# Graph 2 of a GNN kernel: a wait at every second gather, and the experts' second layer stored by pairs

## What was changed

Two things are changed. GpSimd waits, from the fourth block on and at every second gather of a block, until c - 47 sums are done, where c is the number of the chunk to be gathered; before, it waited from the fifth block on at gathers 4, 8 and 12 of a block, until c - 57 were done. The experts' second layer writes two tiles of 128 tokens side by side into one PSUM bank, and VectorE adds the bias to both in one instruction (one tile where a group has only one). PSUM banks 4 and 7 alternate by pairs then, no longer by tiles.

```diff
         downs = {}
         for bi, (_, gi) in enumerate(blk):
-            for j in range(groups[gi][1]):
-                downs[(bi, j)] = len(downs)
...
+            for j in range(0, groups[gi][1], 2):
+                downs[(bi, j // 2)] = len(downs)
...
+        def pair_end(bi, j):
+            return j % 2 == 1 or groups[blk[bi][1]][1] == 1
...
                 for k in range(W2):
                     c = i * W2 + k
-                    if r >= 4 and k and k % 4 == 0:
-                        g.wait_ge(m["p_sm"], W2 * (r - 4) + 7 + k)
+                    if r >= 3 and k and k % 2 == 0:
+                        g.wait_ge(m["p_sm"], W2 * (r - 3) + 1 + k)
                     g.indirect_dma_start(out=Gt2[s][:, k, :], out_offset=None, in_=g2.table,
                                          in_offset=bass.IndirectOffsetOnAxis(ap=g2.idx[:, c:c + 1], axis=0)).then_inc(m["l_g"][s], 16)
...
-                n, w = downs[(bi, j)], ei % 2
-                b = (4, 7)[n % 2]
-                if n >= 2:
+                n, w = downs[(bi, j // 2)], ei % 2
+                b, o = (4, 7)[n % 2], D * (j % 2)
+                if n >= 2 and j % 2 == 0:
                     pe.wait_ge(v_y, n - 1)
                 for f in range(4):
                     if j == 0:
                         pe.wait_ge(a_gel, 4 * bi + f + 1)
-                    t = pe.matmul(pbank[b][:, 0:D], hh[:, bi % 2, f, j * 128:j * 128 + 128], W2s[:, w, f, :], start=f == 0, stop=f == 3)
-                t.then_inc(p_dn, 1)
+                    t = pe.matmul(pbank[b][:, o:o + D], hh[:, bi % 2, f, j * 128:j * 128 + 128], W2s[:, w, f, :], start=f == 0, stop=f == 3)
+                if pair_end(bi, j):
+                    t.then_inc(p_dn, 1)
...
-                v.tensor_tensor(Yb[sl][:, j % 2, :], pbank[(4, 7)[n % 2]][:, 0:D], b2B[:, ei, :], ALU.add).then_inc(v_y, 1)
+                v.tensor_tensor(Yb[sl][:, 0:k, :], pbank[(4, 7)[n % 2]][:, 0:k * D].rearrange("p (t d) -> p t d", t=k),
+                                b2B[:, ei, :].unsqueeze(1).broadcast_to([128, k, D]), ALU.add).then_inc(v_y, 1)
```

More of the change, by code:

```diff
@@ L438, in build @@
         for bi, (_, gi) in enumerate(blk):
-            for j in range(groups[gi][1]):
-                downs[(bi, j)] = len(downs)
[L441 to L449, removed]
+            for j in range(0, groups[gi][1], 2):
+                downs[(bi, j // 2)] = len(downs)
+        last_down = {bi: downs[(bi, (groups[gi][1] - 1) // 2)] for bi, (_, gi) in enumerate(blk)}
+        def pair_end(bi, j):
+            return j % 2 == 1 or groups[blk[bi][1]][1] == 1
+        y_end = [16 * len(range(k, len(downs), NYB)) for k in range(NYB)]
         def sp_tile_map(sp, q, made, value, lt, ll):
@@ L472, in sp_ffn @@
                 _, bi, j = op
-                n = downs[(bi, j)]
-                if n in stores:
+                n = downs[(bi, j // 2)]
+                if pair_end(bi, j):
                     ei, gi = blk[bi]
                     t0, nt = groups[gi]
-                    ti, k, sl = t0 + j, (1 if nt == 1 else 2), stores[n]
+                    ti, k, sl = t0 + j, (1 if nt == 1 else 2), n % NYB
                     sp.wait_ge(v_y, n + 1)
@@ L2350, in v_ffn @@
                 _, bi, j = op
-                ei = blk[bi][0]
-                n = downs[(bi, j)]
-                sl = slot_of[n] % NYB
+                if not pair_end(bi, j):
+                    return
+                ei, k = blk[bi][0], j % 2 + 1
+                n = downs[(bi, j // 2)]
+                sl = n % NYB
                 v.wait_ge(p_dn, n + 1)
-                if slot_of[n] >= NYB:
-                    v.wait_ge(l_y[sl], 16 * (slot_of[n] // NYB))
-                v.tensor_tensor(Yb[sl][:, j % 2, :], pbank[(4, 7)[n % 2]][:, 0:D], b2B[:, ei, :], ALU.add).then_inc(v_y, 1)
+                if n >= NYB:
+                    v.wait_ge(l_y[sl], 16 * (n // NYB))
+                v.tensor_tensor(Yb[sl][:, 0:k, :], pbank[(4, 7)[n % 2]][:, 0:k * D].rearrange("p (t d) -> p t d", t=k),
+                                b2B[:, ei, :].unsqueeze(1).broadcast_to([128, k, D]), ALU.add).then_inc(v_y, 1)
         def v_edges2(v, m, lo, hi, base, fill, tag):
```

## The computation

```python
x = x + gnn(layernorm(x))    # graph 1: 6250 nodes, 100000 edges, 8 heads of 32
x = x + ffn(layernorm(x))    # graph 2 and the experts
# ffn: x has 6250 rows of D = 256 here; 4 experts, top 2
h = (x @ W_gat)                                   # 16 columns: 4 heads x 4 experts
src, dst = edges plus self loops                  # graph 2
e = leaky_relu(a_src[src] + a_dst[dst], 0.2)
alpha = softmax of e over the edges of one dst
scores = mean over heads of layernorm(segment_sum(h[src] * alpha) + b_gat)
w = softmax(top_k(scores, 2))
for ei in range(4):
    hh = gelu(x @ W1[ei] + b1[ei])                # 256 -> 512
    out += g[ei] * (hh @ W2[ei] + b2[ei])         # 512 -> 256: the second layer
```

## The kernel as it stood

| what | value |
|---|---|
| time, median of 3 runs | 2470.12 us (2468.04 to 2472.64) |
| profiled execution: its own time, and its span | 2471.38 us, 2469.6 us |
| PE busy | 2063.3 us (84%) |
| DVE busy | 1916.9 us (78%) |
| POOL busy | 1642.9 us (67%) |
| ACT busy | 859.0 us (35%) |
| graph 2's gathers (L679), first to last start | 1508.3 to 2350.4 us |

### Profiler output for the unedited kernel

How to read it: one execution, slowest core, us unless ns; L and a number is a source line. 1 busy time by engine, 2 the same in 40 slices (tenths; PEclk the granted TensorE clock), 3 DMA queues, 4 the chain that set the end, 5 groups by cost and what they waited for, 6 DMA issues and landing times.

```text
span 2469.6 us, 39044 instructions
## 1 busy us (share of the span) xinstructions
PE 2063.3 (84%) x10816; PEld 1308.7 (53%) x10816; DVE 1916.9 (78%) x5403; ACT 859.0 (35%) x2046; POOL 1642.9 (67%) x1778
## 2 busy tenths in 40 slices
PE   0967877689999989999976787999999899999916
PEld 0634444455655545555644455666555555555615
DVE  7588999899999999999986983565655555555557
ACT  6531111123333323333312664444433344343313
POOL 0456777777777767777775554777777777777700
PEclk9987999799999989999988787999999999999958
DMA  5344444444444444444447001333333323223259
GB/s 165 104 129 110 124 123 121 127 123 123 118 122 116 122 110 117 115 121 117 119 117 197 3 7 34 76 80 88 69 73 69 84 69 69 71 69 69 61 187 347
DMA packets 159492, 263.19 MB, mean 107 GB/s; under 512 B 42246, under 2 KB 81988, under 8 KB 159268
## 3 DMA queue, kind: packets, MB, share of 16 engines
q0 software_dynamic: 61376, 124.22, 21.9%
q1 hardware_dynamic: 97892, 136.33, 17.3%
HBM read 219.59 MB, written 40.84 MB: 105 GB/s over the span
## 4 chain that ended last, share of the span: by engine, by line
PE 51%; DVE 22%; issue 13%; POOL 8%; DMA 2%; DVEq 2%; ACT 1%; SPq 0%; ACTq 0%
PE pb L1301 10%; PE pb L1218 9%; PE pb L1204 9%; PE pb L1189 8%; PE pb L1317 3%; POOL tab L679 3%; PE pb L1181 2%; DVE big L1574 2%; POOL early L679 2%; DVE x_sb L2285 2%; PE pb L1096 2%; PE pb L1190 2%; POOL dl L679 1%; DVE x_sb L2194 1%; DVEq L1562 1%
## 5 line engine op out<-in xcount | busy, mean ns | idle before, releaser
L745 POOL DMA_INDIRECT Gb<-table,idx x560 | 601.9, 1075 | 231.8 <-issue 153.8
L1218 PE MATMUL pb<-Gb,early 128*128 128x256 f32 x1568 | 395.7, 396 | 48.7 <-DVE idx L2357 48.5
L1204 PE MATMUL pb<-big,Gb 128*128 128x512 f32 (+1 forms) x832 | 413.6, 612 | 9.9 <-DVE acc L1732 8.7
L1301 PE MATMUL pb<-Gb,Sall 128*128 128x264 f32 x1120 | 372.8, 433 | 42.6 <-DVE big L1574 42.3
L2285 DVE TENSOR_SCALAR x_sb<-iota,x_sb 128x610 bf16<-128x610 f16 x1024 | 408.1, 440 | 0.0
L1218 PEld LDWEIGHTS pb<-Gb,early 128*128 128x128 f32 x1568 | 288.7, 194 | 136.6 <-DVE idx L2357 64.2
L1189 PE MATMUL pb<-x_sb 128*128 128x512 bf16 x1024 | 348.7, 380 | 4.7 <-DVE x_sb L2285 3.1
L745 POOL DMA_INDIRECT early<-table,idx x272 | 287.6, 1058 | 88.4 <-issue 76.5
L823 ACT ACTIVATE x_sb<-pb 128x512 f16<-128x512 f32 x256 | 152.8, 597 | 398.8 <-PE pb L1181 398.8
L679 POOL DMA_INDIRECT dl<-table,idx x224 | 221.1, 987 | 86.5 <-issue 82.6
L833 ACT ACTIVATE early<-pb,b1c 128x512 f32<-128x512 f32 (+1 forms) x208 | 137.8, 662 | 397.1 <-PE pb L1204 396.6
(11 more groups left out here) (455 smaller groups left out, 3374.5 us busy)
## 6 DMA issues: line engine op xcount, KB each, us to landing
Sall<-dlT SPq DMA_DIRECT2D x186, 256.0 KB, 3.5
Y<-idx SPq DMA_DIRECT2D x96, 256.0 KB
big<-Y SPq DMA_DIRECT2D x16, 1024.0 KB, 11.1
x_sb<-in_x_dram SPq DMA_DIRECT2D x8, 1536.0 KB, 16.4
Gb<-table,idx POOLq DMA_INDIRECT x560
early<-table,idx POOLq DMA_INDIRECT x480
out_dram<-x_sb SPq DMA_DIRECT2D x24, 256.0 KB
Gb<-in_L_ffn_W_dram SPq DMA_DIRECT2D x8, 512.0 KB, 6.2
```

The source lines that it names most:

```text
L745: g.indirect_dma_start(out=G1[i % 3][:, k, :], out_offset=None, in_=g1.table, in_offset=bass.IndirectOffsetOnAxis(ap=g1.idx[:, c:c + 1], a ...
L1204: t = pe.matmul(pbank[b][:, 0:nt * 128], W1s[:, w, k, f * 128:f * 128 + 128], xT[:, t0:t0 + nt, k * 128:k * 128 + 128], start=k == 0, stop ...
L1218: t = pe.matmul(pbank[b][:, 0:D], hh[:, bi % 2, f, j * 128:j * 128 + 128], W2s[:, w, f, :], start=f == 0, stop=f == 3)
L1301: t = pe.matmul(sbank[m % 3][:, 0:g1.R], S1[:, i % 2, k, :], G1[(i - 2) % 3][:, k, :], start=first, stop=last)
```

## A guess before measuring

The prediction took the kernel, where the change acts, to be bound by GpSimd issuing gathers. Terms of 0 us for the waits and 0 to -2 us for the paired add gave 2470.1 - 1 = 2469 us, range 2460 to 2478.

## Timing with the edit

About level: a run takes 0.24% more time than it did.

The kernel took 2476.14 us (median of 30 runs, 2472.41 to 2479.81), against 2470.16 us for the kernel before in the same sessions (30 runs, 2465.32 to 2476.74). The ratio is 1.0024, 95% interval 1.0018 to 1.0029: about 6 us slower. The profiled execution after took 2476.64 us, with a span of 2474.8 us.

A forecast was written before the change was run, and what follows sets the result against it.

The forecast's parts named there:

- GpSimd's gathers set the end of graph 2: Graph 2: GpSimd issuing 656 gathers, 1.29 us each, bounds the kernel where the change acts; the sums never hold it.
- The work after the last gather's start: After graph 2's last gather: the work was claimed unchanged by the paired add.
- The added waits are met when reached and cost nothing: GpSimd's new waits from the fourth block on: already met when reached, 0.305 us like other gaps; term 0 us.
- The paired add spares VectorE time: Experts' second layer: 100 adds replace 196, 0.69 us for 512 columns against 0.420 for 256; VectorE spared 15 us.
- TensorE would be spared part of its 47.2 us of waiting: TensorE's waits for the experts' adds, 47.2 us: the paired add was to spare part of them.
- Neither is on the path while GpSimd issues without a pause: Time spared on VectorE and TensorE by the paired add lies off the path; term 0 to -2 us.
- Faster is possible if fewer vector instructions disturb the gathers: Graph 2's gathers that take up to 1.45 us: fewer vector instructions might disturb them; chance of faster 0.24.
- The strongest way to slower, 2478 us: About 160 added waits cost GpSimd 0.05 us each, or hold it early while it leads; chance of slower 0.18.

## Looking back

### Why the prediction was wrong: GpSimd's pace was not its own

The forecast was 2469 us, a microsecond under the kernel before; the measured 2476.14 us lies within the stated range of 2460 to 2478, but on the other side of the kernel before. The main cause: graph 2 is paced by GpSimd's 656 gathers, and a gather that starts while VectorE makes one-hots (the 0/1 matrices with which TensorE sums the chunks; two inputs in SBUF) is held: it ends 0.82 us after the one-hot does, where 0.944 us is its whole length otherwise. Merging the experts' bias adds by pairs moved VectorE's one-hots against the gathers, so that more of them were met, and longer. With the tiles paired and GpSimd's waits left as they were the kernel took 2474.20 us against 2468.72, and the gathers' busy time rose from 643.3 to 649.2 us; with each one-hot replaced by a reduction of the same length with one input in SBUF, which holds no gather, pairs took 2456.40 us and single tiles 2455.98.

Point by point:

- **GpSimd's gathers set the end of graph 2: right.** They run without a pause from about 1509 to 2357 us, and the whole loss is in that stretch: 848.3 us after, 842.1 before. The work after the last gather's start was forecast unchanged and took 117.5 us where it took 119.2.
- **The added waits are met when reached and cost nothing: right as far as it can be measured.** Gaps ended by the sums last 0.305 us, like the others. With the new waits and single tiles the kernel took 2470.56 us, ratio 1.0006 (0.9997 to 1.0015); with single tiles and no such wait at all 2469.32 us, ratio 0.9999 (0.9989 to 1.0009).
- **The paired add spares VectorE time: right.** An add of 512 columns takes 0.68 us against 2 x 0.42; the forecast said 0.69, and 15 us in all, where the adds fell from 82.5 to 67.7 us. That TensorE would be spared part of its 47.2 us of waiting did not come: those waits fell to 9.7 us, and its waits for the reduction of the sums rose from 19.3 to 58.1.
- **"Neither is on the path while GpSimd issues without a pause", so 0 to -2 us: wrong, and this is the step that failed.** The forecast priced VectorE's shorter adds at nothing or a gain, because VectorE was off the path. It took the length of a gather for GpSimd's own. In its place the runs showed 5.5 us of loss with the tiles paired and the old waits, through longer gathers (5.9 us more in sum). The profile before had the sign against it: a median of 0.944 us beside a longest of 1.457. The 105 gathers over 1.0 us take 23.5 us more than as many of 0.944 us would, and none begun with VectorE idle took over 1.03 us. Of that, 11.5 us belonged to 56 gathers started in one-hots; it was 17.7 us on 71 with the tiles paired and the old waits, and 16.1 us on 67 with the whole change.
- **"Faster is possible if fewer vector instructions disturb the gathers": the mechanism was seen, its sign was not.** The add that was merged disturbs no gather: 63 gathers started in it at a mean of 0.942 us; one of its inputs is in PSUM. Taking time from it removes no disturbance; it only moves the instructions that do disturb.
- **The strongest way to slower, 2478 us, gave nearly the right time for wrong reasons:** it named a cost per wait or GpSimd held early, and neither was seen.

Why the pairs' timing is worse than that of single tiles can be said only in part. In 32 of the 41 blocks before, and in 35 after, VectorE stops about 6 us until the last gather of a block has landed. It starts again 1.0 to 1.2 us after a gather's start in 18 blocks before, 21 after, and 30 with pairs and the old waits. Its one-hots may so fall at much the same phase in many blocks, and a small change of what stands before them is repeated; this is argued, not shown. From the kernel before to the whole change, the lengthening on the first one-hot of a block rose from 1.8 to 3.9 us, and on the last from 0.2 to 3.7, while on the third it fell from 3.9 to 2.6. But a delay of 0.55 us added after the scores, with single tiles, raised the gathers' time by only 2.4 us and the kernel's by 1.5 (ratio 1.0006, 0.9997 to 1.0015). That the direction of such a move could be forecast is not shown.

Open too: the whole change is 0.24% slower than the kernel before, and the pairs with the old waits 0.18%. The difference fits the 0.06% of the new waits with single tiles, but neither is clear of no difference. In the one profile of the whole change the gathers begun with VectorE idle take 0.9464 us, and 0.9445 to 0.9455 in the other four with true one-hots and nothing added; one execution of each does not show whether the waits do that.

The Trainium skill, "SBUF — State Buffer", section "Who interferes with whom", states that a VectorE instruction with two SBUF inputs contends with a GpSimd instruction that reads SBUF, and one with at most one SBUF input, outside its two-port modes, does not. The trace agrees in both halves for these instructions: 1.149 us for gathers begun in one-hots, 0.942 in adds from PSUM, 0.941 in the reduction with one SBUF input that replaced the one-hots in one run. The page infers that a `tensor_tensor`, which takes only the read side of the shared ports, leaves the making of descriptors alone. Here a gather, an indirect DMA whose indices lie in SBUF, is delayed by one, and the measurement decides; whether by its index read or by its descriptors no run here shows. One instruction with one large SBUF input, the making of the transposed one-hots, holds gathers too; no run here shows in which mode it works.

### What to carry to other kernels

When an engine that issues gathers sets the pace, look at the spread of its instruction's length, not only at its median and its gaps: here the part above the minimum belonged to another engine. Sort the gathers by what VectorE does at their start before costing a change of VectorE "off the path". In this kernel a stand-in of the same length with one SBUF input in place of the one-hots took 14 us off the time; it was not tried here in a form that still computes the one-hots.

### What the runs showed of the hardware

How long a gather is held follows from when the one-hot ends. Over the five profiled executions with true one-hots and no added instruction (the kernel before, the whole change, the pairs with the old waits, the new waits with single tiles, and single tiles with no wait on the sums), for the gathers begun in a one-hot:

| one-hot ends, us after the gather's start | gathers | mean us of the gather |
|---|---|---|
| 0.1 to 0.2 | 26 | 0.969 |
| 0.2 to 0.3 | 84 | 1.048 |
| 0.3 to 0.4 | 58 | 1.166 |
| 0.4 to 0.5 | 31 | 1.265 |
| 0.5 to 0.6 | 61 | 1.381 |
| 0.6 to 0.7 | 21 | 1.447 |
| 0.7 to 0.8 | 17 | 0.944 |

Four gathers with less than 0.1 us to go, and two whose one-hot the timeline shows in one row with its neighbour, are left out. Up to 0.7 us, each 0.1 us more of one-hot is 0.1 us more of gather: it is held, not slowed. In the trace's nanoseconds, all 265 gathers of these executions that began 0.04 us or more after a one-hot's start and with 0.16 us or more of it to go ended 0.813 to 0.830 us after the one-hot's end.

The last row is the other order. These one-hots began at most 0.03 us before the gather, the gather took its ordinary 0.944 us, and the one-hot took 0.72 to 0.76 us instead of 0.68. So within a few hundredths of a microsecond it turns who waits for whom. A one-hot that begins up to 0.3 us after a gather's start does not hold it: the 33 such gathers of before take 0.942 us, none over 0.95.

Other instructions of VectorE hold gathers as well. The messages' subtractions, also with two inputs in SBUF, do (31 gathers of before begun in one, mean 1.18 us). So does the making of the transposed one-hots (128x1024, 0.52 us), which reads one large tensor and a column of 128 numbers. Its mean is lower, 1.042 us over 25 gathers of before, because some of these began near one of its ends. The 72 gathers of the five executions that began 0.10 us or more into one, with 0.16 us or more to go, all ended 0.811 to 0.827 us after it, as with the one-hots. The 22 with as much to go that began within its first 0.1 us were not held: none took over 0.948 us, and the instruction took up to 0.545 us instead of 0.486. Two large inputs in SBUF are thus not needed to hold a gather. With the same 0.16 us to go and 0.04 us gone, none of 197 gathers begun in bias adds took over 0.957 us, and none of 153 begun in reductions of the sums over 0.949 us; each of these instructions reads PSUM. Which property of an instruction decides is not shown further.

The DMA traffic of the other queue does not explain the long gathers. Of the gathers of before that began with VectorE idle, the 38 in whose first 0.944 us that queue's packets took 60% or more of the 16 DMA engines lasted 0.9455 us on average, and the 184 with under 5% lasted 0.9443.
